# Cross attention: which 32-row squares of the turned probabilities GpSimd copies and which the DMA queues move

### What is the reference?

```python
    x = x + _L0_attn_ref(_layernorm(x, axis=-1), ...)
    x = x + _L0_xattn_ref(_layernorm(x, axis=-1), ctx_512, ...)
    x = x + _L0_ffn_ref(_layernorm(x, axis=-1), ...)
    ...

    def _L1_xattn_ref(hidden_q, kv_c, Wq, w_kc_q, w_kc_kv, W_qr, W_kr, Wo):
        ...
        kv_r = _apply_rope(kv_c, sin_k[None], cos_k[None])
        q_r = jnp.einsum('bshq,hqr->bhsr', q_big, W_qr)
        k_r = jnp.einsum('bld,hdr->bhlr', kv_r, W_kr)
        scores = jnp.einsum('bhsr,bhlr->bhsl', q_r, k_r)
        attn = jax.nn.softmax(scores, axis=-1)
        ctx_c = jnp.einsum('bhsl,bld->bhsd', attn, kv_r)
        ctx_lat = jnp.einsum('bhsd,hkd->bhsk', ctx_c, w_kc_kv)
        ...
        return ctx @ Wo.T
```

### Which lines change?

GpSimd copies two squares of every block column, the square `qi == l` and the next one, `qi == (l + 1) % 4`. The sync engine issues 8 DMA moves for a group instead of 12, that is 16 for a batch instead of 24, each of the same size as before. GpSimd does 8 copies for a group instead of 4, each of the same size as before, one waiting for the one before. The counts that the semaphores wait for follow. Nothing else is changed.

```diff
--- before.py
+++ after.py
@@ -1432,6 +1432,9 @@
     W1, W2, JB = 3 * KD, KD + 2 * KP, NB * 32
     PIECES = {5: [(0, 0, 1)], 6: [(0, 1, 4)], 7: [(0, 4, 7)], 8: [(0, 7, 10)], 9: [(0, 10, 12), (1, 0, 1)],
               10: [(1, 1, 5)], 11: [(1, 5, 9)], 12: [(1, 9, 12)]}
+    COPIED = [(l, (l + 1) % 4) for l in range(4)]
+    OWN = sum(len(part) for part in COPIED)
+    MOVED = 16 * (16 - OWN)
     TURNED_AT = (0, KP, LK - 2 * KP, LK - KP)
     SLOTS = (8, 10, 9, 11, 6, 0, 2, 4, 1, 3, 5, 7)
     ctx, kt, v, nv = ahead.ctx, ahead.kt, ahead.v, ahead.nv
@@ -1501,7 +1504,7 @@
                 eng.wait_ge(valued, 2 * (b - 1) + g + 1)
             for l in lanes:
                 for qi in range(4):
-                    if qi != l:
+                    if qi not in COPIED[l]:
                         eng.dma_start(*part_at(g, l, qi)).then_inc(moved[g][b % 2], 16)
 
         with Work(nc) as block:
@@ -1578,7 +1581,7 @@
                     if b > 2:
                         pool.wait_ge(valued, 2 * (b - 3) + 2)
                         pool.wait_ge(v_stored[b % 3], 16 * (b // 3))
-                    pool.wait_ge(kept_own, 8 * (b - 2) + 4)
+                    pool.wait_ge(kept_own, OWN * (2 * (b - 2) + 1))
                     ahead.rope(pool, b)
 
                 def own(b, g):
@@ -1591,13 +1594,16 @@
                         pool.wait_ge(roped, min(b + 2 + g, B))
                     if b - (g == 0) > 0:
                         pool.wait_ge(scattered, b - (g == 0))
+                    done = OWN * (2 * b + g)
                     for l in range(4):
-                        if l > 0 or g + b > 0:
-                            pool.wait_ge(kept_own, 4 * (2 * b + g) + l)
-                        pool.tensor_copy(*part_at(g, l, l)).then_inc(kept_own, 1)
+                        for qi in COPIED[l]:
+                            if done > 0:
+                                pool.wait_ge(kept_own, done)
+                            pool.tensor_copy(*part_at(g, l, qi)).then_inc(kept_own, 1)
+                            done += 1
 
                 def scatter(b):
-                    pool.wait_ge(kept_own, 8 * b + 12 if b + 1 < B else 8 * B)
+                    pool.wait_ge(kept_own, OWN * (2 * b + 3 if b + 1 < B else 2 * B))
                     if b + 1 == B:
                         pool.wait_ge(normed, 2)
                         pool.tensor_copy(ct[:, :, b, 0:S], cn[:, b % 2].rearrange("c (s h) -> c h s", s=S)).then_inc(scattered, 1)
@@ -1685,8 +1691,8 @@
                             pe.wait_ge(ahead.v_loaded[b % 2], 16 * (b // 2 + 1))
                     for j in range(first, end):
                         if j == NP:
-                            pe.wait_ge(moved[g][b % 2], 192 * (b // 2 + 1))
-                            pe.wait_ge(kept_own, 8 * b + 4 * g + 4)
+                            pe.wait_ge(moved[g][b % 2], MOVED * (b // 2 + 1))
+                            pe.wait_ge(kept_own, OWN * (2 * b + g + 1))
                         for odd in range(2):
                             out = C_ps[odd * CW:(odd + 1) * CW, g, 0:z - a]
                             if j < NP:
@@ -1756,8 +1762,8 @@
                     g = group(k)
                     dve.wait_ge(exp_ready, n + 1)
                     if b > 0 and k == FIRST[g]:
-                        dve.wait_ge(moved[g][(b - 1) % 2], 192 * ((b - 1) // 2 + 1))
-                        dve.wait_ge(kept_own, 8 * (b - 1) + 4 * g + 4)
+                        dve.wait_ge(moved[g][(b - 1) % 2], MOVED * ((b - 1) // 2 + 1))
+                        dve.wait_ge(kept_own, OWN * (2 * (b - 1) + g + 1))
                     to = blocks[g][:, :, k - FIRST[g]].rearrange("q l j b -> q j l b")
                     squares = p[:, n % 2, 2 * KP:LK - 2 * KP].rearrange("q (j l b) -> q j l b", j=NB, l=4)
                     dve.transpose(to[:, 1:NB - 1], squares[:, 1:NB - 1]).then_inc(inner_blocked, 1)
```

### What does the profiler show before the change?

One profiled execution on the slowest core, in us unless ns is written; L12 is line 12 of the kernel. 1 busy time (PEld: TensorE's weight loads), 2 busy tenths in 40 slices (PEclk: granted clock), 3 DMA queues, 4 the chain that ended last, 5 costly groups with the idle time before them and its releaser, 6 DMA issues. The chain is left out here.

```text
span 3214.1 us, 48214 instructions
## 1 busy us (share of the span) xinstructions
PE 2927.4 (91%) x17993; PEld 1703.9 (53%) x17997; DVE 1876.2 (58%) x3657; ACT 1245.7 (39%) x1997; POOL 873.8 (27%) x743
## 2 busy tenths in 40 slices
PE   4899999869999899899999989989899999677999
PEld 3755555545455463455556557753455555346444
DVE  6568888642222357778875143347788885654222
ACT  3456666511111242555554122222456554424221
POOL 4325555400343124333333000004333333211000
PEclk8899999979999899999999999999999999888999
DMA  1148898614122112377775010012367775001111
GB/s 32 53 124 179 177 181 172 135 29 134 35 105 92 52 43 78 88 152 171 168 148 138 11 42 25 26 43 78 77 154 165 153 167 134 15 12 24 39 40 33
DMA packets 221444, 299.25 MB, mean 93 GB/s; under 512 B 127178, under 2 KB 149052, under 8 KB 218764
## 3 DMA queue, kind: packets, MB, share of 16 engines
q1 hardware_dynamic: 220348, 294.39, 39.2%
q10 hardware_dynamic: 864, 1.77, 0.2%
HBM read 120.52 MB, written 21.38 MB: 44 GB/s over the span
## 5 line engine op out<-in xcount | busy, mean ns | idle before, releaser
L1796 ACT ACTIVATE l2x_shared<-l2x_shared,l2x_a_low 128x1500 f32<-128x1500 f32 x112 | 173.3, 1547 | 160.4 <-DVE l2x_shared L1748 156.5
L1796 ACT ACTIVATE l1x_shared<-l1x_shared,l1x_a_low 128x1500 f32<-128x1500 f32 x112 | 173.3, 1548 | 159.6 <-DVE l1x_shared L1748 156.1
L1796 ACT ACTIVATE l0x_shared<-l0x_shared,l0x_a_low 128x1500 f32<-128x1500 f32 x112 | 173.3, 1548 | 146.4 <-DVE l0x_shared L1748 145.7
L1660 PE MATMUL l0x_a_S_ps<-l0x_kt,l0x_a_q 64*128 64x366 f32 (+1 forms) x896 | 176.0, 507 | 3.5 <-DVE l0x_shared L1748 3.0
L1660 PE MATMUL l1x_a_S_ps<-l1x_kt,l1x_a_q 64*128 64x366 f32 (+1 forms) x896 | 178.6, 515 | 0.6 <-DVE l1x_shared L1748 0.6
L1660 PE MATMUL l2x_a_S_ps<-l2x_kt,l2x_a_q 64*128 64x366 f32 (+1 forms) x896 | 178.4, 515 | 0.6 <-DVE l2x_shared L1748 0.6
L2040 DVE TENSOR_TENSOR l0f_times_up<-l0f_gate,l0f_U 128x448 f32<-128x448 f32 x64 | 39.8, 621 | 236.9 <-PE l0f_U L1958 236.9
L2009 ACT ACTIVATE l0f_gate<-l0f_G 128x448 f32<-128x448 f32 x72 | 39.2, 545 | 310.7 <-PE l0f_G L1953 310.7
L1353 POOL TENSOR_TENSOR l2x_q_straight<-l2x_q_straight,l2x_q_crossed 128x448 f32<-128x448 f32 x48 | 54.5, 1136 | 339.6 <-DVE l2x_q_crossed L1344 339.6
L1695 PE MATMUL l1x_a_C_ps<-l1x_space,l1x_v 128*64 128x192 f32 (+1 forms) x1024 | 121.8, 373 | 21.7 <-DMA l1x_space<-l1x_a_blocks 18.9
L1695 PE MATMUL l2x_a_C_ps<-l2x_space,l2x_v 128*64 128x192 f32 (+1 forms) x1024 | 117.8, 363 | 20.8 <-DMA l2x_space<-l2x_a_blocks 17.2
(11 more groups left out here) (678 smaller groups left out, 6478.7 us busy)
## 6 DMA issues: line engine op xcount, KB each, us to landing
l0x_space<-normed SPq DMA_DIRECT2D x192, 128.0 KB
l1x_space<-normed SPq DMA_DIRECT2D x192, 128.0 KB
l2x_space<-normed SPq DMA_DIRECT2D x192, 128.0 KB
l0x_space<-l0x_a_blocks SPq DMA_DIRECT2D x186, 96.0 KB, 3.3
l1x_space<-l1x_a_blocks SPq DMA_DIRECT2D x186, 96.0 KB, 3.3
l2x_space<-l2x_a_blocks SPq DMA_DIRECT2D x186, 96.0 KB, 3.4
l0f_gu<-in_L_ffn_gu SPq DMA_DIRECT2D x36, 256.0 KB, 2.6
l0x_a_q<-l0x_qa SPq DMA_DIRECT2D x32, 224.0 KB
```

The costliest lines, as they stand in the source:

```text
L1660: last = pe.matmul(S_ps[:, 2 * pair + rows_, 0:w], q[lane, b % 2, k * 128:(k + 1) * 128], kt[lane, b % 2, pair * W1:pair * W1 + w], start= ...
L1796: act.activation(p[:, n % 2], p[:, n % 2], ACT.Exp, bias=low[:, n % 2, 1:2], scale=-1.0, accum_out=den[:, b % 2, k:k + 1]).then_inc(exp_re ...
```

### How long did it take before?

| what | value |
|---|---|
| median of 3 runs | 3181.08 us (3168.54 to 3193.82) |
| the profiled execution: span of its trace | 3214.1 us |
| TensorE (PE) busy | 2927.4 us, 91% |
| VectorE (DVE) busy | 1876.2 us, 58% |
| ScalarE (ACT) busy | 1245.7 us, 39% |
| GpSimd (POOL) busy | 873.8 us, 27% |
| DMA queue of the sync engine | 294.39 MB, 39.2% of 16 engines' span |
| the stretch 1431 to 1457 us, in the second cross attention | PE busy 26.00 of 26.00 us, clock 1.00, DMA engines busy 0.94 |
| the stretch 1379 to 1405 us, in the second cross attention | PE busy 22.97 of 26.00 us, clock 0.87, DMA engines busy 0.72 |

### What did the forecast say?

TensorE was taken to set the pace in the three cross attentions; 40 us of stops plus 3 of clock minus 5 at the ends gave 38 us profiled, taken as 33 us: 3148 us, 8 chances in 10 for 3112 to 3182.

### What happened to the run time?

Faster: a run takes 1.1% less time than it did.

The changed kernel takes 3149.22 us, the median of four runs (3146.17 to 3155.91), against 3181.41 us (3168.54 to 3193.82) for the kernel before on the same chip. The ratio is 0.9886, with a 95% interval of 0.9852 to 0.9921. On a second occasion the two took 3160.58 and 3219.27 us, a ratio of 0.9833 (0.9782 to 0.9883). It is mainly the kernel before that varies from run to run and from one occasion to the next.

The account below looks back on a forecast made before the run.

Parts of the forecast that it names:

- TensorE sets the pace and stops only where moved squares land late: Three cross attentions: TensorE's value product waits for moved squares 21.7, 18.6 and 13.3 us, 53.6 us of the profiled span.
- Twelve issues take longer than eight, so the last one starts 2.5 us earlier, and fewer bytes unload the DMA engines, so most stops vanish: Sync engine's moves: issuing falls from 7.48 to 5.0 us, a third of the bytes goes; most 2 to 7 us stops shrink.
- Three quarters of 53.6 us, 40 us: TensorE's stops for moves in the three cross attentions: three quarters of 53.6 us expected to go, 40 us gained.
- 3 us of clock: TensorE after a stop: granted clock was 0.87 over one 26 us stretch; some 3 us expected back.
- GpSimd's extra copies fit into its idle time in steady batches: Steady batches: 4.33 us more copying in group 0, 3.47 in group 1, fitting 4.76 and 4.21 us idle; no TensorE stop.
- 5 us at the ends: End of each cross attention: GpSimd's last copies not overlapped, at most 3.47 us each, 10 us in all; 5 us counted lost.
- An ordinary run is 33 us shorter than the profiled one and waits somewhat less, so 5 us less gain: Whole kernel: the 38 us gain on the profiled span was taken as 33 us for an ordinary run.
- The rival: stops that come from somewhere other than the moves' own load: First cross attention batches slip 2 us, ends cost 10 us, stops have another source: about 3213 us; slower by over 1%: 0.10.

Follow-up runs that it names:

- the packed version: Kernel before with 12 full moves; inverses stored in HBM as 128 rows of 7, fetched as one run per partition, reordered by GpSimd's read: 3141.94 us, ratio 0.9785.
- the run with the wide store alone: Kernel before with only the inverses' store written as 128 packets of 28 bytes, fetch unchanged, so output wrongly scaled: 3145.75 us, ratio 0.9784.

### Why was the prediction right?

The prediction was 3148 us, and 3149.2 us was measured. The main cause of the gain: eight moves are issued in 5.0 us and twelve take 8.0, so they end sooner, and the lateness of single moves no longer reaches TensorE. In the second and third cross attention, 10 of 30 bundles of group 1 completed 7.4 to 10.5 us behind their last issue before the change, and TensorE, which takes such a bundle some 6 us behind its last issue, stopped for all ten. After the change 10 of 30 were late again (4.6 to 9.2 us), but TensorE takes them some 10 us behind and stopped for none; its stops for the moves fell from 53.6 to 1.8 us. What makes moves late is no load of their own: it is a store of 896 packets of 4 bytes to HBM in the same queue. With that store as 128 packets of 28 bytes no bundle was late, and the kernel before took 3141.9 us with all its moves.

- *TensorE sets the pace and stops only where moved squares land late.* Right. The sums of the batches' lengths in the three stages fell by 13.4, 29.9 and 25.6 us, 68.9 of the 69.8 us between the profiled spans.

- *Twelve issues take longer than eight, so the last one starts 2.5 us earlier, and fewer bytes unload the DMA engines, so most stops vanish.* The first half is right, and TensorE's margin grew by even more, 4 us. The second half is not: the engines were not too full for twelve whole moves. With the small store replaced by 128 packets of 28 bytes (the fetch and GpSimd's read to match), the kernel before took 3141.9 us with every move and byte in place, against 3210.2 us beside it. Ending sooner can be had by smaller moves too: 12 moves of two thirds of their bytes took 0.9811 of the time, though 569 packets were slow, as many as before. The change has a by-product, in that the store stands 4 to 9 us ahead of the next moves and not 1 to 5, and the packets that took over 1.5 us fell from 551 to 65. That is the smaller part: with the store held back to 3.4 us ahead of the next moves, the kernel with 8 moves had 580 slow packets again and still took 3181.7 us against 3210.2. Of the 22.8 us between its profiled span and that of the changed kernel on another occasion, 8.4 are in the batches and 8.3 at the three ends, where a fetch waits for the store.

- *Three quarters of 53.6 us, 40 us.* Too low for the profiled execution, in which 51.8 us went.

- *3 us of clock.* Too low by far. After a stop of 5.75 us TensorE ran at a granted clock of 0.50 for 6 us. In the second cross attention the batches before were 29.9 us longer in all than after, and the stops in them came to 18.9 us; the 11 us between are the clock and the restart behind the stops, which I did not tell apart.

- *GpSimd's extra copies fit into its idle time in steady batches.* Right: it waits for others 1.57 and 1.49 us there. With the copies doubled and nothing else changed the kernel took 1.0049 of before, most of it in one stop at each end. With three squares copied GpSimd set the pace, at 3286 us.

- *5 us at the ends.* Too low: TensorE stopped for GpSimd for 4.3, 2.9 and 3.5 us, 10.7 us, where it was 2.2 before. Where VectorE copied the second squares of the last group, the kernel took 3143.7 us for 3160.6.

- *An ordinary run is 33 us shorter than the profiled one and waits somewhat less, so 5 us less gain.* This is the step that was mis-sized most, and errors cancelled in it. The profiled pair differ by 69.8 us and the ordinary runs on that chip by 32.2 us. The profiled execution of before, 3214.1 us, was about as slow as the medians on the three other occasions (3210 to 3219 us). The size of the stalls differs from run to run and from one occasion to the next, so that 33 us came out near 32.2 us, with several terms too small, is in part luck.

- *The rival: stops that come from somewhere other than the moves' own load.* That part was true, and still the time did not end on that side, because moves that end sooner bear the lateness that the store causes.

The Trainium skill, page "DMA: Bandwidth & Descriptors", section "Specifications", asks for transfers of 512 bytes or more for the full rate and says that shorter ones are a read-modify-write. The runs agree that 4-byte stores to HBM are to be avoided (3141.9 against 3210.2 us); no row shows a read-modify-write, and packets of 28 bytes, far under 512, did no harm that shows. The same page, under "Why small descriptors are slow (HBM only)", says that transfers within SBUF don't suffer from being small. Here moves within SBUF of 4 KB a packet did suffer, up to 6.9 us for 0.3 us, behind small stores to HBM in the same queue.

Open: what inside the DMA engines holds the packets up, why moves issued ahead of the store complete late with it, and why a burst stalls some batches and not others. Only the store's packets (size and number together) and its place were varied. That the fetch of the inverses, whose packets grew from 256 to 1792 bytes in the packed version, plays no part follows only from the run with the wide store alone, 3145.8 us with 3 slow packets. The counts of late bundles are of one profiled execution for each kernel. In the first cross attention, which gave 13.4 of the 68.9 us, TensorE waited more for group 0's moves (9.3 us) than for group 1's (4.0), and how much of its gain is distance and how much is the earlier end was not told apart.

### What carries over to other kernels?

When a transfer lands late only now and then, look for what else is in its queue before taking bytes out of it: putting a store of 3.5 KB into 28-byte packets brought 68 us here, and taking a third of the moved bytes out on top of it, with the last group split between two engines, 9 us more. Then see how long before its use the transfer is issued: 4 us more of margin hid moves that were as late as before. Lay a small tensor out in HBM so that each partition's part is one run, and let the engine that reads it back do the reordering in its access pattern, which cost GpSimd nothing that counts (1.86 us for its scaling and not 1.84). Take work onto an idle engine only after adding up its whole period; two squares left it 1.5 us, three made it the bottleneck, and the last group, where nothing overlaps, wants its own split.

### What did the runs show of the hardware?

- A store of 896 packets of 4 bytes to HBM kept its waiter for 9.6 us on average and 11.3 us at most, with 12 moves ahead of it in the queue, though its packets' own records take some 7 ns each; some 3 to 9 us behind its first packets, transfers within SBUF dropped from about 200 GB/s to between 0 and 82 GB/s for 2 to 4 us.
- In the same place in the queue, a store of the same 3.5 KB completed 9.3 us behind its issue (median) in 896 packets and 1.5 us behind it in 128.
- Moves issued ahead of that store completed late as well: with 190 of 192 semaphore increments there at 1374.65 us, the last two came at 1380.64 and 1381.98 us.
- The same kernel before took 3181, 3210, 3218 and 3219 us on four occasions, while the versions whose store has 28-byte packets took 3133 to 3146 us on two of them. That fits a spread that is the stalls', but none of these versions ran on the first occasion, when the kernel before was fastest.
- Four VectorE copies of 32x768 in the last group took 4.84 us and GpSimd's own four beside them 3.95 us, where GpSimd's take 3.47 us alone; VectorE's alone were not measured.
